# First part of 567 segments, two backward chunks beside each flow chunk, summed one turn later

## The chip, the cores and the metric

The kernel runs on one core of one Trainium2 chip. The metric is device time in microseconds. The engines are PE (TensorE, with PEld for its weight loads), DVE (VectorE), ACT (ScalarE), POOL (GpSimd) and SP (SyncE, which here only issues transfers).

## The reference

Two graph layers over 12,500 nodes with 32 features and 400,000 edges sorted by target. The first layer (two Gaussian mixture convolutions) is not touched in its work. The second is:

```
flow_fwd = concat([x[future], x[past], edge_attr]);  flow_bwd = concat([x[past], x[future], edge_attr])
flow     = mlp(concat([flow_fwd, flow_bwd]))          # 80 -> 64 -> 64
total    = segment_sum(flow, concat([future, past]), 12500)
x        = layernorm(x + mlp(total))                  # 64 -> 64 -> 32
```

with `past = src`, `future = dst`. The edges come sorted by dst; src is random.

## The kernel before

The nodes are 98 blocks of 128. Edges are worked in segments of 512 (`CH`, four per partition), 782 in all. The program is a row of stages with a barrier between them: ordering, window tables, first convolution (with a tally of source blocks on ACT beside it), products and norms, second convolution, tables for the flow, `flow`, `backward_sums`, and the last small network.

`flow` makes 784 turns, two to a pair (u = 0 and 1), each with one segment. In turn n:

- SP (`load`, L1436) loads the segment's src, dst and attributes; POOL (`gather`, L1480) gathers a row of 128 hidden pre-activations for each edge by four indirect transfers, and sends the 512 backward rows of turn n - 1 (66 floats each: 64 hidden, a one, the source node) to `bwd_dram` by four more (`send`, L1470). Each backward row goes to the place of its source's block, so that afterwards the rows of one block lie together.
- DVE (`keys`, L1540) makes lo, m, blki, hm, srcf, the one-hots hot_s (blocks, L1558) and hot (nodes of the window, L1564), then sel, pos, miss and idx (L1577 to L1584, the places of the backward rows), then adds the forward sums of turn n - 1 to F (`add`, L1516).
- PE (`hidden`, L1662) ranks by hot_s (L689, L691), turns hot and the attributes (L1668, L1671), makes the forward sums of turn n - 1 (`forward`, L1648), completes the ranks, multiplies the attributes and the window's rows into hid_p (L1678, L1680), waits for the gather and adds its rows (L1685).
- ACT copies the turned tiles and makes the relus of turn n - 1 (L1603 to L1606).

The backward rows have to be summed by source. Their place in DRAM is split in two: rows of the first 448 segments (`EARLY_ROWS` 64 times `SQ` 7) and rows of the rest, the late part. `shared_turns` (L909) runs turns of the first part plain (c is None), and the remaining ones shared: each turn also takes one chunk of 1,024 backward rows of the first part. A chunk belongs to one block, so a part has for each block its rows / 1,024, rounded up. SP loads it (`load_sums`, L1446), DVE takes the node in its block (L1544, first thing in `keys`), makes a one-hot of 128 x 1,024 (L1573), PE sums in eight matmuls behind L1680 (`early_sums`, L1655; the trace counts two passes for each), and DVE adds the sum to F one turn later (`add_sums`, L1538). Row buffers, clo and one-hots are double (u).

The order is written out by hand with semaphores. The loads of the row buffers go by these lines (the one-hots wait for the same count, csum_done):

```python
if started(c):
    sp.wait_ge(csum_done[u], c)          # L1449, then the load into crows[u]
...
dve.wait_ge(cloaded[u], (c + 1) * 16)    # L1543, ahead of everything else of keys
...
last.then_inc(csum_done[u], 1)           # L1656, at the end of early_sums(c, u, i)
```

The late part's rows are summed by `backward_sums` after the flow, with four buffers and turns of four chunks, 196 now. Register values that an address needs are loaded from SBUF on the engine (`value_load`).

Of the kernel before, what the change touches and what calls it, by code (L numbers as in the profile page):

```python
# [18 lines left out]
FP32 = mybir.dt.float32  # L19
# [36 lines left out]

SEGS = -(-E // CH)
# [3 lines left out]
EARLY_ROWS = 64  # L61
# [3 lines left out]
EARLY_EP, LATE_EP = EA1 // EARLY_ROWS, EB // EARLY_ROWS  # L65
# [59 lines left out]
def build(nc, x, src, dst, ea16, ea3, w, out):  # L125
    ctx = ExitStack()
    with ctx:
# [3 lines left out]
        def sem(name):  # L131
# [10 lines left out]
        NCT, NCS = table_chunks(CH), table_chunks(CHS)  # L142
# [20 lines left out]
        shared_rows = [Z[:, shared_at + u * TS * BW:shared_at + (u + 1) * TS * BW].rearrange("p (t w) -> p t w", t=TS) for u in range(2)]  # L163
        shared_at += 2 * TS * BW
        shared_hot = [Z[:, shared_at + u * CHS:shared_at + (u + 1) * CHS].rearrange("p (t w) -> p t w", t=TS) for u in range(2)]
        shared_at += 2 * CHS
        jump = Z[:, shared_at:shared_at + NB1]
        first = [sb(f"first{k}", [P, NB1]) for k in range(2)]
# [12 lines left out]
        thr, thr_h = sb("thr", [P, NT]), sb("thr_h", [P, NT])  # L181
        below = [sb(f"below{k}", [P, NT]) for k in range(2)]
# [35 lines left out]
             lower_b, upper_b, first[1], jump, ea16_copied, tables_in, qp_stored, (off_s, blk_s, less_first_s, shared_rows, shared_hot), *by_target)  # L218
# [308 lines left out]
def flow_tables(nc, tag, below, begin, jump, col, ones, tab_i, tab_f, row_off, row_blk, to_row, loops, wt, wh, bias_h, wn2_h, ident,  # L527
# [3 lines left out]
    ch, CQ = CHS, table_chunks(CHS) // P  # L531
# [5 lines left out]
    with ExitStack() as own:  # L537
# [42 lines left out]
        def _(dve):  # L580
            link = chained(dve, vec)
            nc.vector.tensor_scalar(below[:, 0:NB1], below[:, 0:NB1], float(EARLY_EP), 0.5, ALU.add, ALU.mult).then_inc(halved, 1)
# [41 lines left out]
        @block.tensor  # L624
        def _(pe):
            pe.wait_ge(halved, 1)
            nc.tensor.matmul(total_p[:, 0:NB1], ones[0:EARLY_ROWS, :], below[0:EARLY_ROWS, 0:NB1], start=True, stop=True)
            nc.tensor.matmul(late_p[:, 0:NB1], ones[EARLY_ROWS:P, :], below[EARLY_ROWS:P, 0:NB1],
                             start=True, stop=True).then_inc(totals, 1)
# [306 lines left out]
def gmm_sums(nc, go, tag, edge_rows, table, K, with_count, mu, nis, k0, Z, col2, row_off, row_lower, row_upper, row_shift,  # L936
# [4 lines left out]
    with ExitStack() as own:  # L941
# [80 lines left out]
        def _(dve):  # L1022
# [6 lines left out]
            if tally is not None:  # L1029
                nc.vector.memset(src_f[EARLY_ROWS:P, LATE_EP:EARLY_EP], float(PAD)).then_inc(late_end, 1)  # L1030
# [54 lines left out]
        def _(act):  # L1085
# [299 lines left out]
def flow(nc, go, tag, s_src, s_dst, s_ea16, qp_dram, bwd_dram, PQ, F, wt, ident, col, col2, ones, ones_b,  # L1385
# [3 lines left out]
    with ExitStack() as own:  # L1389
# [32 lines left out]
        crow_off, crow_blk, cless_first, crows, chot = shared  # L1422
        clo = two("clo", [P, TS])
        cloaded, clo_ready, chot_ready, csum_done, cadded = (sem2(n) for n in (
            "cloaded", "clo_ready", "chot_ready", "csum_done", "cadded"))
        jump_row = own.enter_context(nc.sbuf_tensor(f"{tag}_jump_row", [1, T, NB], FP32))
        spare = two("spare", [P, T])
        begin_row = own.enter_context(nc.sbuf_tensor(f"{tag}_begin_row", [1, T, NB], FP32))
        INIT = 12
# [3 lines left out]
        def _(sp):  # L1433
# [68 lines left out]
        def _(dve):  # L1502
            begin, link = looped(dve, vec, 7)
            nc.vector.tensor_copy(begin_row[:, :, :], first[0:1, 0:NB].unsqueeze(1).to_broadcast([1, T, NB])).then_inc(init, 1)
            nc.vector.tensor_copy(jump_row[:, :, :], jump[0:1, 0:NB].unsqueeze(1).to_broadcast([1, T, NB])).then_inc(init, 1)
            for u in range(2):
                nc.vector.memset(ea[u][:, :, :], 0.0).then_inc(init, 1)
                dve.wait_ge(init, 4 * u + 3)
# [7 lines left out]
            def add(i, u, c):  # L1516
# [3 lines left out]
                if c is not None:  # L1520
                    dve.wait_ge(cadded[u], c + 1)
# [10 lines left out]
            def add_sums(c, u, i):  # L1532
                b = dve.value_load(crow_blk[0:1, bass.ds(2 * c + u, 1)], min_val=0, max_val=NB)
                dve.wait_ge(csum_done[u], c + 1)
                j, v = before(i, u)
                dve.wait_ge(added[v], 2 * j + 2)
                f = F[:, bass.ds(b * P, P)]
                nc.vector.tensor_tensor(f, f, sum_p[u][0:FW, P:2 * P], ALU.add).then_inc(cadded[u], 1)  # L1538

            def keys(i, u, c=None):  # L1540
                begin(i, u)
                if c is not None:
                    dve.wait_ge(cloaded[u], (c + 1) * 16)  # L1543
                    nc.vector.tensor_scalar(clo[u][:, :], crows[u][:, :, BW - 1], cless_first[:, bass.ds(2 * c + u, 1)],  # L1544
                                            None, ALU.add).then_inc(clo_ready[u], 1)
# [39 lines left out]
                if started(i) or u:  # L1585
                    add(*before(i, u), None if c is None or not (started(c) or u) else before(c, u)[0])
# [4 lines left out]
            shared_turns(dve, loops, keys, finish, lambda: dve.wait_ge(tables_in, 3 * 16))  # L1591
# [33 lines left out]
        def _(pe):  # L1625
# [3 lines left out]
                             start=True, stop=True, skip_group_check=True)  # L1629
# [11 lines left out]
            def forward(i, u, c=None):  # L1641
# [3 lines left out]
                if c is not None:  # L1645
                    pe.wait_ge(cadded[u], c + 1)
# [4 lines left out]
            def early_sums(c, u, i):  # L1651
                pe.wait_ge(chot_ready[u], c + 1)
                pe.wait_ge(added[u], 2 * i)
                for j in range(TS):
                    last = nc.tensor.matmul(sum_p[u][0:FW, P:2 * P], crows[u][:, j, 0:FW], chot[u][:, j, :], start=(j == 0), stop=(j == TS - 1))  # L1655
                last.then_inc(csum_done[u], 1)  # L1656

            def jump_ahead():
                nc.tensor.matmul(rank_p[:, 0:T * NB], ones[0:1, :], jump_row[:, :, :].rearrange("p t b -> p (t b)"),
                                 start=False, stop=True, skip_group_check=True)  # L1660

            def hidden(i, u, c=None):  # L1662
# [9 lines left out]
                if started(i) or u:  # L1672
                    forward(*before(i, u), None if c is None or not (started(c) or u) else before(c, u)[0])
# [8 lines left out]
                if c is not None:  # L1682
                    early_sums(c, u, i)
# [213 lines left out]
```

## Time and profile before

| | |
|---|---|
| median of 3 runs | 16753.43 us (16750.78 to 16758.37) |
| the profiled execution | 16736.94 us, span 16735.1 us |
| busy | PE 10113.7, PEld 7755.0, DVE 8764.4, ACT 3230.9, POOL 12067.0 us |
| granted clock of PE | 0.732 in the mean |
| flow, plain turns | about 8300 to 12890 us of the span |
| flow, shared turns | about 12890 to 16325 us |
| backward_sums | about 16325 to 16675 us |

Times within a row are microseconds unless marked ns. A group's "idle before" is time in which the engine stood still just ahead of these instructions, with what ended it. "PEclk" 1.00 is 2.4 GHz and 0.50 is 1.2 GHz. SPq rows are the issues of transfers.

### The profile page before, as it was taken

How to read it: one execution, taken by the hardware profiler on the slowest of the kernel's cores; microseconds unless marked ns; L12 is line 12 of the kernel's file. 1: busy time of each engine (PE TensorE's matmuls, PEld its weight loads, DVE VectorE, ACT ScalarE, POOL GpSimd, SP SyncE). 2: the span in 40 equal slices, each digit the busy share in tenths (PEclk: the TensorE clock that was granted, in tenths of full speed). 3: DMA queues.
4: the chain of work that ended last, by engine and by line, in shares of the span. 5: the costliest groups of instructions: out<-in, count | busy, mean ns of one | idle time of the engine just before them, and what ended most of it. 6: DMA issues, size and time to landing. Idle time of an engine off the chain costs nothing. (4 is left out here: it accounts for less than half of the span.)

```text
span 16735.1 us, 272557 instructions
## 1 busy us (share of the span) xinstructions
PE 10113.7 (60%) x48596; PEld 7755.0 (46%) x48596; DVE 8764.4 (52%) x25571; ACT 3230.9 (19%) x9671; POOL 12067.0 (72%) x12772
## 2 busy tenths in 40 slices
PE   4555555554454555445566666666666777777779
PEld 3444444444444444444444444444444555555558
DVE  5555555556555555555544444444444555555557
ACT  1222222222000000000222222222222222222221
POOL 6777777774777777777477777777777777777770
PEclk6666666666555555555688888888888999999999
DMA  2111111113111111111111111111112333333334
GB/s 42 16 16 16 16 15 15 15 15 74 15 15 15 15 15 15 15 15 15 27 43 43 43 43 43 43 43 43 43 43 48 69 69 69 69 69 69 69 67 131
DMA packets 1866496, 653.67 MB, mean 39 GB/s; under 512 B 1596508, under 2 KB 1697084, under 8 KB 1865662
## 3 DMA queue, kind: packets, MB, share of 16 engines
q0 software_dynamic: 401952, 415.23, 11.3%
q1 hardware_dynamic: 1462264, 236.31, 9.0%
q10 hardware_dynamic: 2246, 1.77, 0.1%
q8 instruction: 11, 0.18, 0.0%
q14 instruction: 23, 0.19, 0.0%
HBM read 535.79 MB, written 149.80 MB: 41 GB/s over the span
## 5 line engine op out<-in xcount | busy, mean ns | idle before, releaser
L1125 PE MATMUL conv_agg<-conv_wx,conv_hot 128*128 128x193 f32 (+1 forms) x12544 | 3962.2, 491 | 3955.0 <-DVE conv_wx L1049 3955.0
L1125 PEld LDWEIGHTS conv_agg<-conv_wx,conv_hot 128*128 128x128 f32 x12544 | 3283.8, 309 | 4633.1 <-DVE conv_wx L1049 3490.5
L1475 POOL DMA_INDIRECT backward_rows<-flow_bwd,flow_idx x3136 | 3079.5, 982 | 959.5 <-issue 956.3
L1015 POOL DMA_INDIRECT conv_rows<-h_rows,conv_srci x3136 | 2959.6, 944 | 1047.1 <-issue 920.0
L1486 POOL DMA_INDIRECT flow_qp<-qp_rows,flow_srci x3136 | 2998.7, 956 | 963.1 <-issue 796.8
L1015 POOL DMA_INDIRECT conv_rows<-in_x,conv_srci x3136 | 2963.4, 945 | 995.3 <-issue 941.4
L1685 PE MATMUL flow_hid_p<-flow_qp,ident 128*128 128x512 f32 x1568 | 1061.0, 764 | 1576.1 <-DMA flow_qp<-qp_rows,flow_srci 1574.4
L1041 DVE TENSOR_TENSOR Z<-Z,conv_agg 64x193 f32 (+1 forms) x1568 | 519.0, 331 | 2829.6 <-PE conv_agg L1125 2825.9
L1049 DVE TENSOR_TENSOR conv_wx<-conv_rows,conv_wgt_p 128x768 f32<-128x768 f32 (+1 forms) x1568 | 1392.6, 888 | 474.6 <-DMA conv_rows<-h_rows,conv_srci 341.2
L1617 ACT ACTIVATE flow_hot_t<-flow_hot_p 128x512 f32<-128x512 f32 x784 | 468.1, 597 | 6053.4 <-PE flow_hot_p L1668 6053.4
L1097 ACT ACTIVATE conv_wgt_p<-conv_logw 128x24 f32<-128x24 f32 (+1 forms) x1568 | 301.3, 192 | 6378.8 <-DVE conv_logw L1076 6378.8
L1648 PE MATMUL flow_sum_p<-flow_hot,flow_fwd 128*65 128x128 f32 x6272 | 982.1, 307 | 841.8 <-ACT flow_fwd L1603 841.8
L1648 PEld LDWEIGHTS flow_sum_p<-flow_hot,flow_fwd 128*65 128x65 f32 x6272 | 776.4, 155 | 1061.2 <-issue 847.7
L1073 DVE TENSOR_TENSOR conv_hot<-conv_col_p,conv_lo 128x512 f32<-128x512 f32 x1568 | 1078.8, 688 | 3.7 <-ACT conv_lo L1090 2.7
L1685 PEld LDWEIGHTS flow_hid_p<-flow_qp,ident 128*128 128x128 f32 x1568 | 260.7, 209 | 1727.8 <-DMA flow_qp<-qp_rows,flow_srci 1726.4
L1680 PEld LDWEIGHTS flow_hid_p<-flow_pq_win,flow_hot_t 128*128 128x128 f32 x6272 | 843.8, 195 | 433.9 <-issue 433.9
L1577 DVE TENSOR_TENSOR flow_sel<-flow_rank_p,flow_hot_s 128x392 f32<-128x392 f32 x784 | 439.4, 560 | 1093.4 <-PE flow_rank_p L691 1093.0
L1678 PE MATMUL flow_hid_p<-wc,flow_ea_t 128*128 128x512 f32 x1568 | 963.8, 700 | 0.0
L1680 PE MATMUL flow_hid_p<-flow_pq_win,flow_hot_t 128*128 128x128 f32 x6272 | 829.7, 275 | 0.0
L1526 DVE TENSOR_TENSOR YHF<-YHF,flow_sum_p 65x64 f32 x784 | 170.1, 217 | 1210.8 <-issue 780.2
L1584 DVE TENSOR_TENSOR flow_idx<-flow_pos,flow_miss 128x4 int32<-128x4 f32 x784 | 128.1, 163 | 1257.7 <-DMA backward_rows<-flow_bwd,flow_idx 1257.5
L1655 PE MATMUL flow_sum_p<-Z 128*65 128x128 f32 x5344 | 637.9, 273 | 0.0
(313 smaller groups left out, 14261.0 us busy)
## 6 DMA issues: line engine op xcount, KB each, us to landing
Z<-backward_rows SPq DMA_DIRECT2D x334, 264.0 KB
bwd_rows<-backward_rows SPq DMA_DIRECT2D x196, 264.0 KB
conv_rows<-in_x,conv_srci POOLq DMA_INDIRECT x3136, 2.4
conv_rows<-h_rows,conv_srci POOLq DMA_INDIRECT x3136, 2.4
flow_qp<-qp_rows,flow_srci POOLq DMA_INDIRECT x3136
backward_rows<-flow_bwd,flow_idx POOLq DMA_INDIRECT x3136
conv_srci<-edges_src SPq DMA_DIRECT2D x1568, 2.0 KB
conv_dsti<-edges_dst SPq DMA_DIRECT2D x1568, 2.0 KB
```

The costliest lines, as they stand in the source:

```text
L1015: pool.indirect_dma_start(out=rows[u][:, j, :], out_offset=None, in_=table[:, :], in_offset=bass.IndirectOffsetOnAxis(ap=srci[u][:, j:j + ...
L1041: nc.vector.tensor_tensor(z, z, agg[u][0:HW, 0:W], ALU.add).then_inc(added[u], 1)
L1049: nc.vector.tensor_tensor(wx[u][:, :, 0:K * C].rearrange("p t (k c) -> p t k c", c=C), rows[u][:, :, :].unsqueeze(2).to_broadcast([P, T, K ...
L1073: nc.vector.tensor_tensor(hot[u][:, :, :], col2_p[:, bass.ds(shift, P)].unsqueeze(1).to_broadcast([P, T, P]), lo[u][:, :].unsqueeze(2).to_ ...
L1125: last = nc.tensor.matmul(agg[u][:, 0:W], hot[u][:, j, :], wx[u][:, j, :], start=(j == 0), stop=(j == T - 1))
L1475: pool.indirect_dma_start(out=bwd_dram[:, :], out_offset=bass.IndirectOffsetOnAxis(ap=idx[u][:, j:j + 1].bitcast(U32), axis=0), in_=bwd[u] ...
L1486: pool.indirect_dma_start(out=qp[u][:, j, :], out_offset=None, in_=qp_dram[:, :], in_offset=bass.IndirectOffsetOnAxis(ap=srci[u][:, j:j + ...
L1648: last = nc.tensor.matmul(sum_p[u][0:FW, 0:P], fwd[u][:, j, :], hot[u][:, j, :], start=(j == 0), stop=(j == T - 1))
L1655: last = nc.tensor.matmul(sum_p[u][0:FW, P:2 * P], crows[u][:, j, 0:FW], chot[u][:, j, :], start=(j == 0), stop=(j == TS - 1))
L1678: nc.tensor.matmul(hid_p[u][:, :], ea_t[u][:, :], wt["wc"][:, :, :].rearrange("p t h -> p (t h)"), start=True, stop=False)
L1680: nc.tensor.matmul(hid_p[u][:, j * 2 * H:(j + 1) * 2 * H], hot_t[u][:, j, :], pq_win[u][:, :], start=False, stop=False, skip_group_check=True)
L1685: nc.tensor.matmul(hid_p[u][:, :], ident[:, :], qp[u][:, :, :].rearrange("p t h -> p (t h)"), start=False, stop=True).then_inc(hid_done[u], 1)
```

## The change

The first part gets 567 segments (`EARLY_ROWS` 81). Each shared turn takes two chunks (h = 0 and 1) in place of one: four row buffers, four clo, four one-hots (now tiles of their own), two loads a turn. The one-hots are made at the end of `keys`, and PE sums the chunks of turn n in turn n + 1 (`before(c, u)`); DVE adds the two sums in that turn's successor. The partition of the tally changes with the parts (96 and 32 partitions), some small tiles move into YHF, the chunk tables hold 640 entries in place of 512, and the row that jumps the ranks to the late part is copied in the middle of the flow in place of its start.

```diff
-EARLY_ROWS = 64
+EARLY_ROWS = 81
+TALLY_ROWS = 96
...
-EARLY_EP, LATE_EP = EA1 // EARLY_ROWS, EB // EARLY_ROWS
+EARLY_EP, LATE_EP = EA1 // TALLY_ROWS, EB // (P - TALLY_ROWS)
...
-        NCT, NCS = table_chunks(CH), table_chunks(CHS)
+        NCT, NCS = table_chunks(CH), shared_chunks()
...
             def load_sums(c, u):
-                off = sp.value_load(crow_off[0:1, bass.ds(2 * c + u, 1)], min_val=0, max_val=EA1)
                 if started(c):
                     sp.wait_ge(csum_done[u], c)
                     plain(sp, go)
-                sp.dma_start(crows[u].rearrange("p t w -> p (t w)"),
-                             bwd_dram[bass.ds(off, CHS), :].rearrange("(p t) w -> p (t w)", t=TS)).then_inc(cloaded[u], 16)
+                for h in range(2):
+                    off = sp.value_load(crow_off[0:1, bass.ds(4 * c + 2 * u + h, 1)], min_val=0, max_val=EA1)
+                    sp.dma_start(crows[2 * u + h].rearrange("p t w -> p (t w)"),
+                                 bwd_dram[bass.ds(off, CHS), :].rearrange("(p t) w -> p (t w)", t=TS)).then_inc(cloaded[u], 16)
...
             def add_sums(c, u, i):
-                b = dve.value_load(crow_blk[0:1, bass.ds(2 * c + u, 1)], min_val=0, max_val=NB)
-                dve.wait_ge(csum_done[u], c + 1)
+                w, v = before(c, u)
+                dve.wait_ge(csum_done[v], w + 1)
                 j, v = before(i, u)
                 dve.wait_ge(added[v], 2 * j + 2)
-                f = F[:, bass.ds(b * P, P)]
-                nc.vector.tensor_tensor(f, f, sum_p[u][0:FW, P:2 * P], ALU.add).then_inc(cadded[u], 1)
+                for h in range(2):
+                    b = dve.value_load(crow_blk[0:1, bass.ds(4 * w + 2 * (1 - u) + h, 1)], min_val=0, max_val=NB)
+                    if h:
+                        dve.wait_ge(cadded[u], 2 * (c + u) - 1)
+                    f = F[:, bass.ds(b * P, P)]
+                    nc.vector.tensor_tensor(f, f, sum_p[u][0:FW, (h + 1) * P:(h + 2) * P], ALU.add).then_inc(cadded[u], 1)
 
             def keys(i, u, c=None):
                 begin(i, u)
                 if c is not None:
-                    dve.wait_ge(cloaded[u], (c + 1) * 16)
+                    dve.wait_ge(cloaded[u], (c + 1) * 32)
...
-                if c is not None:
-                    if started(c) or u:
-                        k, v = before(c, u)
-                        add_sums(k, v, before(i, u)[0])
-                    dve.wait_ge(clo_ready[u], c + 1)
-                    if started(c):
-                        dve.wait_ge(csum_done[u], c)
-                    nc.vector.tensor_tensor(chot[u], cols_p[:, P:2 * P].unsqueeze(1).to_broadcast([P, TS, P]),
-                                            clo[u][:, :].unsqueeze(2).to_broadcast([P, TS, P]), ALU.is_equal).then_inc(chot_ready[u], 1)
+                if c is not None and started(c):
+                    add_sums(*before(c, u), before(i, u)[0])
...
                 if started(i) or u:
-                    add(*before(i, u), None if c is None or not (started(c) or u) else before(c, u)[0])
+                    add(*before(i, u), None if c is None or not started(c) else before(c, u)[0])
+                if c is not None:
+                    dve.wait_ge(clo_ready[u], 2 * c + 2)
+                    if started(c):
+                        dve.wait_ge(csum_done[u], c)
+                    for h in range(2):
+                        nc.vector.tensor_tensor(chot[2 * u + h][:, :, :], cols_p[:, P:2 * P].unsqueeze(1).to_broadcast([P, TS, P]),
+                                                clo[2 * u + h][:, :].unsqueeze(2).to_broadcast([P, TS, P]), ALU.is_equal).then_inc(chot_ready[u], 1)
...
             def early_sums(c, u, i):
-                pe.wait_ge(chot_ready[u], c + 1)
                 pe.wait_ge(added[u], 2 * i)
-                for j in range(TS):
-                    last = nc.tensor.matmul(sum_p[u][0:FW, P:2 * P], crows[u][:, j, 0:FW], chot[u][:, j, :], start=(j == 0), stop=(j == TS - 1))
-                last.then_inc(csum_done[u], 1)
+                w, v = before(c, u)
+                for h in range(2):
+                    pe.wait_ge(chot_ready[v], 2 * w + 1 + h)
+                    for j in range(TS):
+                        last = nc.tensor.matmul(sum_p[u][0:FW, (h + 1) * P:(h + 2) * P], crows[2 * v + h][:, j, 0:FW],
+                                                chot[2 * v + h][:, j, :], start=(j == 0), stop=(j == TS - 1))
+                last.then_inc(csum_done[v], 1)
```

## Rows read from the trace of the kernel before

**Rows 1.** Windows: microseconds busy (instructions) of each engine, granted clock, DMA, GB/s.

```profile
8800.00:12400.00 3600.00, 2402.21 (x11662) 1599.57 (x11660) 1461.23 (x4944) 757.25 (x2472) 2738.20 (x2827) 0.83 0.19 43
13200.00:15600.00 2400.00, 1760.75 (x11541) 1327.82 (x11540) 1319.09 (x4000) 506.19 (x1652) 1825.77 (x1884) 0.96 0.31 69
16350.00:16700.00 350.00, 347.58 (x3097) 340.23 (x3096) 271.13 (x393) 65.53 (x198) 0.00 (x0) 1.00 0.52 143
4400.00:7600.00 3200.00, 1601.69 (x5128) 1345.77 (x5126) 1744.12 (x5127) 300.96 (x1282) 2418.70 (x2564) 0.50 0.14 15
```

**Rows 2.** Groups of the shared part, 13200 to 15600: count, busy, mean, idle before.

```profile
L1475 POOL DMA_INDIRECT backward_rows<-flow_bwd,flow_idx x942 | 925.1, 982 | 287.5 <-issue 287.5
...
L1573 DVE TENSOR_TENSOR Z<-flow_cols_p,flow_clo 128x1024 f32<-128x1024 f32 x236 | 286.1, 1212 | 0.0
L1685 PE MATMUL flow_hid_p<-flow_qp,ident 128*128 128x512 f32 x470 | 275.9, 670 | 379.0 <-DMA flow_qp<-qp_rows,flow_srci 378.8
...
L1526 DVE TENSOR_TENSOR YHF<-YHF,flow_sum_p 65x64 f32 x235 | 51.0, 217 | 348.6 <-issue 347.1 <-PE flow_sum_p L1648 1.5
...
L1584 DVE TENSOR_TENSOR flow_idx<-flow_pos,flow_miss 128x4 int32<-128x4 f32 x236 | 38.5, 163 | 480.2 <-DMA backward_rows<-flow_bwd,flow_idx 480.2
```

**Rows 3.** The page's DMA issues.

```profile
Z<-backward_rows SPq DMA_DIRECT2D x334, 264.0 KB
bwd_rows<-backward_rows SPq DMA_DIRECT2D x196, 264.0 KB
```

**Rows 4.** Timeline of two shared turns: start, duration, engine, line.

```profile
14401.96 0.10 PEld L689 LDWEIGHTS flow_rank_p<-flow_hot_s,lower_b 128*128 128x128 bf16 x1 [0.24 <-issue]
...
14404.55 1.09 PE L1648 MATMUL flow_sum_p<-flow_hot,flow_fwd 128*65 128x128 f32 x8 [1.02 <-ACT flow_fwd L1603]
...
14407.71 1.91 PE L1655 MATMUL flow_sum_p<-Z 128*65 128x128 f32 x16
...
14409.78 0.23 DVE L1544 TENSOR_SCALAR flow_clo<-Z 128x8 f32<-128x8 f32 x1 [0.41 <-issue]
...
14411.33 0.56 DVE L1558 TENSOR_TENSOR flow_hot_s<-flow_cols_p,flow_hm 128x392 bf16<-128x392 f32 x1
...
14411.65 1.12 PE L1685 MATMUL flow_hid_p<-flow_qp,ident 128*128 128x512 f32 x2 [2.03 <-DMA flow_qp<-qp_rows,flow_srci]
14411.82 0.33 SPq L1443 DMA_DIRECT2D flow_srci<-edges_src  x1
...
14412.18 0.10 PEld L689 LDWEIGHTS flow_rank_p<-flow_hot_s,lower_b 128*128 128x128 bf16 x1 [0.24 <-DVE flow_hot_s L1558]
...
14412.82 0.57 SPq L1445 DMA_DIRECT2D flow_ea<-edges_ea  x1
...
14413.15 0.28 DVE L1538 TENSOR_TENSOR YHF<-YHF,flow_sum_p 65x128 f32 x1 [0.31 <-issue]
...
14414.30 0.34 SPq L1451 DMA_DIRECT2D Z<-backward_rows  x1
...
14415.43 1.94 PE L1648 MATMUL flow_sum_p<-flow_hot,flow_fwd 128*65 128x128 f32 x8 [1.10 <-ACT flow_fwd L1603]
...
14420.73 1.91 PE L1655 MATMUL flow_sum_p<-Z 128*65 128x128 f32 x16
```

**Rows 5.** Timeline at the first shared turn.

```profile
12898.47 0.34 SPq L1451 DMA_DIRECT2D Z<-backward_rows  x1
...
12901.16 0.33 DVE L1544 TENSOR_SCALAR flow_clo<-Z 128x8 f32<-128x8 f32 x1 [1.38 <-DMA Z<-backward_rows]
```

**Rows 6.** Windows of one quiet spell and what follows.

```profile
12798.00:12801.00 3.00, 0.00 (x0) 0.00 (x0) 2.11 (x8) 0.00 (x0) 2.29 (x3) 1.00 0.18 48
12802.00:12808.60 6.60, 5.61 (x23) 4.14 (x22) 2.31 (x9) 2.15 (x7) 5.01 (x6) 0.50 0.20 41
12809.00:12818.00 9.00, 6.79 (x43) 4.69 (x41) 3.02 (x9) 2.14 (x7) 6.86 (x8) 1.00 0.19 41
```

**Rows 7.** Groups of the last stage.

```profile
L1761 PE MATMUL bwd_sum_p<-bwd_hot,bwd_rows 128*65 128x128 f32 x3136 | 345.2, 274 | 16.4 <-DVE bwd_hot L1732 16.4
```

More of the change, by code:

```diff
@@ L54, in table_chunks, with shared_chunks @@
     return -(-most_chunks(ch) // P) * P
+def shared_chunks():
+    return -(-4 * MAX_SHARED // P) * P
 SEGS = -(-E // CH)
@@ L162, in build @@
         shared_at = spare_z + 6 * NCS
[L163 to L166, printed above, removed]
+        shared_rows = [Z[:, shared_at + u * TS * BW:shared_at + (u + 1) * TS * BW].rearrange("p (t w) -> p t w", t=TS) for u in range(4)]
+        shared_at += 4 * TS * BW
         jump = Z[:, shared_at:shared_at + NB1]
-        first = [sb(f"first{k}", [P, NB1]) for k in range(2)]
+        first = [YHF[:, (NB1 - 8) * P:(NB1 - 8) * P + NB1], sb("first1", [P, NB1])]
         loops = sb("loops", [P, 12], I32)
@@ L180, in build @@
         valid = sb("valid", [P, 1])
-        thr, thr_h = sb("thr", [P, NT]), sb("thr_h", [P, NT])
-        below = [sb(f"below{k}", [P, NT]) for k in range(2)]
+        thr, thr_h = (YHF[:, NB1 * P - (n + 1) * NT:NB1 * P - n * NT] for n in range(2))
+        below = [YHF[:, NB1 * P - 3 * NT:NB1 * P - 2 * NT], sb("below1", [P, NT])]
         go = sem("waits_met")
@@ L217, in build @@
         flow(nc, go, "flow", s_src, s_dst, s_ea16, qp_dram, bwd_dram, Z, F, wt, ident, col, col2, ones, ones_b,
-             lower_b, upper_b, first[1], jump, ea16_copied, tables_in, qp_stored, (off_s, blk_s, less_first_s, shared_rows, shared_hot), *by_target)
+             lower_b, upper_b, first[1], jump, ea16_copied, tables_in, qp_stored, (off_s, blk_s, less_first_s, shared_rows), *by_target)
         backward_sums(nc, go, "bwd", bwd_dram, F, col, off_s[:, NCS:2 * NCS], blk_s[:, NCS:2 * NCS], less_first_s[:, NCS:2 * NCS], loops)
@@ L528, in flow_tables @@
                 X, PQ, F, qp_dram, tables_in, qp_stored):
-    ch, CQ = CHS, table_chunks(CHS) // P
+    ch, CQ = CHS, shared_chunks() // P
     G = P // C
@@ L581, in _ @@
             link = chained(dve, vec)
-            nc.vector.tensor_scalar(below[:, 0:NB1], below[:, 0:NB1], float(EARLY_EP), 0.5, ALU.add, ALU.mult).then_inc(halved, 1)
+            nc.vector.tensor_scalar(below[:, 0:NB1], below[:, 0:NB1], float(LATE_EP), 0.5, ALU.add, ALU.mult).then_inc(halved, 1)
             nc.vector.memset(wh[:, :], 0.0).then_inc(blank, 1)
@@ L626, in _ @@
             pe.wait_ge(halved, 1)
-            nc.tensor.matmul(total_p[:, 0:NB1], ones[0:EARLY_ROWS, :], below[0:EARLY_ROWS, 0:NB1], start=True, stop=True)
-            nc.tensor.matmul(late_p[:, 0:NB1], ones[EARLY_ROWS:P, :], below[EARLY_ROWS:P, 0:NB1],
+            nc.tensor.matmul(total_p[:, 0:NB1], ones[0:TALLY_ROWS, :], below[0:TALLY_ROWS, 0:NB1], start=True, stop=True)
+            nc.tensor.matmul(late_p[:, 0:NB1], ones[TALLY_ROWS:P, :], below[TALLY_ROWS:P, 0:NB1],
                              start=True, stop=True).then_inc(totals, 1)
@@ L1421, in flow @@
         vec, init, spare_ready = sem("vec"), sem("init"), sem("spare_ready")
-        crow_off, crow_blk, cless_first, crows, chot = shared
-        clo = two("clo", [P, TS])
+        crow_off, crow_blk, cless_first, crows = shared
+        clo = [own.enter_context(nc.sbuf_tensor(f"{tag}_clo{n}", [P, TS], FP32)) for n in range(4)]
+        chot = [own.enter_context(nc.sbuf_tensor(f"{tag}_chot{n}", [P, TS, P], FP32)) for n in range(4)]
         cloaded, clo_ready, chot_ready, csum_done, cadded = (sem2(n) for n in (
             "cloaded", "clo_ready", "chot_ready", "csum_done", "cadded"))
-        jump_row = own.enter_context(nc.sbuf_tensor(f"{tag}_jump_row", [1, T, NB], FP32))
+        begun, jump_set = sem("begun"), sem("jump_set")
         spare = two("spare", [P, T])
         begin_row = own.enter_context(nc.sbuf_tensor(f"{tag}_begin_row", [1, T, NB], FP32))
-        INIT = 12
+        INIT = 11
         block = own.enter_context(nc.Block())
@@ L1504, in _ @@
             nc.vector.tensor_copy(begin_row[:, :, :], first[0:1, 0:NB].unsqueeze(1).to_broadcast([1, T, NB])).then_inc(init, 1)
-            nc.vector.tensor_copy(jump_row[:, :, :], jump[0:1, 0:NB].unsqueeze(1).to_broadcast([1, T, NB])).then_inc(init, 1)
             for u in range(2):
                 nc.vector.memset(ea[u][:, :, :], 0.0).then_inc(init, 1)
-                dve.wait_ge(init, 4 * u + 3)
+                dve.wait_ge(init, 4 * u + 2)
                 nc.vector.memset(ea[u][:, :, EA:EA + 1], 1.0).then_inc(init, 1)
@@ L1520, in add @@
                 if c is not None:
-                    dve.wait_ge(cadded[u], c + 1)
+                    dve.wait_ge(cadded[u], 2 * (c + u))
                 dve.wait_ge(fwd_done[u], i + 1)
@@ L1542, in keys @@
                 if c is not None:
-                    dve.wait_ge(cloaded[u], (c + 1) * 16)
-                    nc.vector.tensor_scalar(clo[u][:, :], crows[u][:, :, BW - 1], cless_first[:, bass.ds(2 * c + u, 1)],
-                                            None, ALU.add).then_inc(clo_ready[u], 1)
+                    dve.wait_ge(cloaded[u], (c + 1) * 32)
+                    for h in range(2):
+                        nc.vector.tensor_scalar(clo[2 * u + h][:, :], crows[2 * u + h][:, :, BW - 1],
+                                                cless_first[:, bass.ds(4 * c + 2 * u + h, 1)], None, ALU.add).then_inc(clo_ready[u], 1)
                 dve.wait_ge(loaded[u], (i + 1) * 48)
@@ L1590, in finish, with set_jump @@
                 add(i, u, c)
-            shared_turns(dve, loops, keys, finish, lambda: dve.wait_ge(tables_in, 3 * 16))
+            def set_jump():
+                dve.wait_ge(tables_in, 3 * 16)
+                dve.wait_ge(begun, 1)
+                nc.vector.tensor_copy(begin_row[:, :, :], jump[0:1, 0:NB].unsqueeze(1).to_broadcast([1, T, NB])).then_inc(jump_set, 1)
+            shared_turns(dve, loops, keys, finish, set_jump)
         @block.scalar
@@ L1628, in _ @@
             nc.tensor.matmul(rank_p[:, 0:T * NB], ones[0:1, :], begin_row[:, :, :].rearrange("p t b -> p (t b)"),
-                             start=True, stop=True, skip_group_check=True)
+                             start=True, stop=True, skip_group_check=True).then_inc(begun, 1)
             def rank(i, u):
@@ L1645, in forward @@
                 if c is not None:
-                    pe.wait_ge(cadded[u], c + 1)
+                    pe.wait_ge(cadded[u], 2 * (c + u))
                 for j in range(T):
@@ L1651, in early_sums @@
             def early_sums(c, u, i):
-                pe.wait_ge(chot_ready[u], c + 1)
                 pe.wait_ge(added[u], 2 * i)
-                for j in range(TS):
-                    last = nc.tensor.matmul(sum_p[u][0:FW, P:2 * P], crows[u][:, j, 0:FW], chot[u][:, j, :], start=(j == 0), stop=(j == TS - 1))
-                last.then_inc(csum_done[u], 1)
+                w, v = before(c, u)
+                for h in range(2):
+                    pe.wait_ge(chot_ready[v], 2 * w + 1 + h)
[3 more added lines that the diff above has]
+                last.then_inc(csum_done[v], 1)
             def jump_ahead():
-                nc.tensor.matmul(rank_p[:, 0:T * NB], ones[0:1, :], jump_row[:, :, :].rearrange("p t b -> p (t b)"),
+                pe.wait_ge(jump_set, 1)
+                nc.tensor.matmul(rank_p[:, 0:T * NB], ones[0:1, :], begin_row[:, :, :].rearrange("p t b -> p (t b)"),
                                  start=False, stop=True, skip_group_check=True)
@@ L1672, in hidden @@
                 if started(i) or u:
-                    forward(*before(i, u), None if c is None or not (started(c) or u) else before(c, u)[0])
+                    forward(*before(i, u), None if c is None or not started(c) else before(c, u)[0])
                 complete(i, u)
@@ L1682, in hidden @@
                 if c is not None:
-                    early_sums(c, u, i)
+                    if started(c) or u:
+                        early_sums(c, u, i)
                 pe.wait_ge(gathered[u], (i + 1) * 16 * T)
```

14 lines of the change are left out of this document (7 added, 7 removed).

## The prediction

> **What bounds the kernel now.** I read the windows by stage first. In the plain part of the flow stage and in its shared part GpSimd is busy for the same 76% of the time, while TensorE goes from 67% to 73% and VectorE from 41% to 55% [rows 1]. So the question is what sets the length of one turn (512 edges). The groups of the shared part answer it: 942 sends in 2400 us are 235.5 turns of 10.19 us [rows 2]. GpSimd issues eight indirect transfers a turn, at 1825.77 / 1884 = 0.969 us in the mean [rows 1] with 287.5 / 942 = 0.305 us ahead of each [rows 2]: 8 x 1.274 = 10.19 us. Nothing else is in its way, so GpSimd's issue is the turn, and the plain part, at the same share of busy time, has the same turn. The other engines wait for it: TensorE 379.0 / 235 = 1.61 us a turn ahead of L1685, for the gather, VectorE 480.2 / 236 = 2.03 us a turn ahead of L1584, for an earlier send [rows 2]. The last stage, with no GpSimd work, is TensorE busy for 99% at the full clock [rows 1].
>
> **What the change makes of the counts.** The edge list of the reference has 400,000 rows, 98 blocks of 128 source nodes. Today the late part has 334 segments, 170,624 rows, 1,741 a block: two chunks of 1,024 for each, 196 [rows 3]. Afterwards it has 215 segments, 109,696 rows, 1,119 a block: still two chunks for each (one for the short last block), 195, rounded to 196 by turns of four. So the last stage keeps its length. Counting the drawn source ids gives the same 196 and 195, and 293 and 298 chunks for the first part. The flow stage keeps its 784 turns. The shared ones go from 334 [rows 3] to 214: pairs of turns are numbered 0 to 391, 567 segments rounded up fill pairs 0 to 283, pair 284 stands between, and 107 are left. As a plain turn costs what a shared one costs, 120 turns turned plain save nothing. The shared turns have 428 places for 298 chunks. The change has nothing to gain from its counts, and its cost is that of 214 heavier turns.
>
> **What the change adds to a shared turn, as work.** TensorE: eight more sums, 1.91 us [rows 4]; 10.19 - 1.61 + 1.91 = 10.49 us. At the full clock alone: L689 at 14401.96 to the end of the sums at 14409.62 is 7.66, with the 0.54 from L1685 to L689 8.20 us [rows 4], and with 1.91 more 10.11. VectorE: 0.23 for a second L1544, 1.21 for a second L1573, 0.28 for a second L1538 and one more register load, half of the 347.1 / 235 = 1.48 us that two of them take ahead of L1526 [rows 2, 4]: 2.46 us against 2.03 of slack, 10.6 us; between a half and all of the 0.41 us ahead of L1544 may be hidden behind the new one-hots, which leaves 10.2 to 10.4. By work alone a turn would be 10.2 to 10.6 us: 0 to 90 us over 214 turns. SP gets one more issue (0.34 us) and has room.
>
> **What the change makes wait.** This is the step that decides. The chunk loaded for turn n is summed in turn n + 1. There are two sets of row buffers, as before, and load_sums for turn n + 2 still waits for csum_done of its own parity, which now counts up only at the end of early_sums in turn n + 1. Today it counts up in turn n itself. The trace shows the sums ending at 14409.62 and VectorE starting the next turn's keys at 14409.78 [rows 4]: the load of turn n + 2 can now be issued only at the moment at which its rows are wanted. VectorE waits for cloaded as the first act of keys, ahead of lo, hot_s and hot, so everything of the turn queues behind that load: the rank, the transposes, ScalarE's copies, forward, and then the very sums that release the next load. It is a closed loop of one turn:
>
> - Sums done to SP's first issue: 0.17 (as from L1685 to L1443) and 0.91 for the value load, which stands behind the wait (the end of L1445 at 14413.39 to L1451 at 14414.30) [rows 4]. Issue 0.34, a second value load 0.91, then issue to VectorE's start on the landed rows 2.69 (12898.47 to 12901.16) [rows 5]. Together 5.02 us. That the second load lands as fast as one alone is my assumption; in the other bound it queues for a further 1 us.
> - Keys: L1544 at 14409.78 to the end of hot_s at 14411.89 is 2.11, and 0.23 for the second clo [rows 4]: 2.34 us.
> - hot_s to L689: 0.29 us. L689 to the first sum at full clock: 14401.96 to 14407.71, 5.75 us [rows 4].
> - Two chunks of sums: 3.82 us.
>
> The loop is 5.02 + 2.34 + 0.29 + 5.75 + 3.82 = 17.22 us, against GpSimd's 10.19. GpSimd is then never late: it idles some 7 us a turn, and gathers land long before L1685.
>
> **The clock of TensorE.** In the loop TensorE does nothing for 7.65 us a turn but L1685 (1.12). The rows show what a quiet spell does: no matmul from 12798 to 12801, then 12802 to 12808.6 at a granted clock of 0.50 (1.2 GHz), then 1.00 (2.4 GHz) again [rows 6]. A stage that is half idle every turn, the second convolution, stays at 0.50 throughout [rows 1]. A turn whose front part fell into such a spell took 14412.18 to 14420.73, 8.55 instead of 5.75 us [rows 4]: 20.02 us for the loop. With the sums at 1.2 GHz too, at 1.94 / 1.09 of their time [rows 4], it is 23.0. The quiet spell is twice that of the row and stands right ahead of the front part, so I take 2.5 of the 2.8 us in the mean, and 19.7 us a turn. The bounds are 17.2 and 23.0.
>
> The Trainium skill speaks to this in TensorE: Matmul & The Clock Gate, section HAM oscillation: a wait for a transfer in each tile of a loop makes every tile start at the low clock. By that rule alone each turn has the slow front, 20.02 us and 18,840 us in all; without it 17.22 us and 18,240. The plain part of the flow, with waits each turn and a mean clock of 0.83 [rows 1], stands between the two.
>
> **The sum.** All shared turns but the first pair wait: 212 turns. 212 x (19.7 - 10.19) = 2,016 us. The other edits are small: six operations over 396 elements and two reductions over twice as many grow by a quarter, some 990 elements, 1.2 us by L1573's 1.21 for 1,024 [rows 2], an estimate; the tally's passes get 4% shorter and lie beside GpSimd, whose 76% pace a convolution as they do the flow [rows 1]; the copy of the jump row moves from the start to the middle, under 1 us; the wider tables land long before they are wanted. Each is within 2 us, whatever hides it. The profiled execution took 16,736.9 us (span 16,735.1); with 2,016 and 1 that is 18,754. The median of the runs lies 16.5 us above that execution: 18,770 us.
>
> **Rivals.**
> - A, the load is hidden: cloaded comes early enough, and only work counts. For it: SP is idle nearly always and a load lands in 2.7 us. Against it: the release comes at the end of the sums, at which the keys start today. Turns of 10.2 to 10.6 us: 16,750 to 16,840 us. Chance 0.08.
> - B, TensorE stays at 1.2 GHz through the sums too: turns of 23 us and more, 16,753 + 212 x 12.8 = 19,470 us or above. For it: the second convolution's 0.50; against it: about 10 us of dense matmuls a turn, after which the rows show a rise. Chance 0.05.
> - C, on the other side: the last stage shrinks with its rows. If 215 / 334 of 196 chunks were left, 70 fewer of 345.2 / 196 = 1.76 us [rows 7] would save 123 us, 16,630 us, if the turns also stayed at 10.19. It decides once a block's late rows fit 1,024; at 1,119 they don't. Chance 0.03.
> - The forecast, turns of 17.2 to 23.0 us: chance 0.84.
>
> **How the numbers follow.** 17.2 us a turn give 16,753 + 212 x 7.0 = 18,240, 23.0 give 19,470. With 1 us for the second load's queue either way of the middle, and a little below for a part of the keys that overlaps, the range is 18,180 to 19,450 and leaves out somewhat under 0.2 (A, B, C). A difference under 0.2% (34 us) can't be told from none in this kernel. Faster takes C, 0.03; same takes the lower third of A, 0.03; slower the rest, 0.94.
>
> **What would show it.** In the changed kernel's shared part: the same 8 indirect transfers a turn but a period near 19.7 us; VectorE's longest wait ahead of L1544's successor, for the rows of the load, about 6 to 8 us a turn, where today that wait is nil; TensorE's wait ahead of L1685 gone, and one ahead of L689 for hot_s in its place; SP's load issued right behind the last sum; GpSimd with some 9 us idle a turn; 428 loads of 264 KB; 196 chunks in the last stage; a granted clock of 0.7 to 0.85 in place of 0.96. The prediction is wrong if VectorE's wait at the head of a turn is under 2 us, if the shared period is under 12, or if the last stage has fewer chunks.

## The result and the profile after

The changed kernel takes 18924.46 us (median of 4 runs, 18911.04 to 18935.9) against 16752.1 before: 1.1299 times as long, 95% interval 1.1284 to 1.1313. The profiled execution has a span of 18933.7 us. The forecast was 18,770, 154 us below, with a range of 18,180 to 19,450.

Windows of the changed kernel: a piece of the plain part, one of the shared part, one of the last stage (columns as in [rows 1]).

```profile
8800.00:12400.00 3600.00, 2406.09 (x11665) 1601.79 (x11664) 1459.85 (x4944) 756.93 (x2471) 2738.32 (x2827) 0.83 0.19 43
...
14600.00:17800.00 3200.00, 1984.14 (x10146) 1496.49 (x10147) 1115.93 (x3131) 334.52 (x1092) 1209.08 (x1248) 0.69 0.19 48
18530.00:18880.00 350.00, 347.57 (x3069) 339.42 (x3068) 268.40 (x387) 65.17 (x197) 0.00 (x0) 0.99 0.53 142
```

The plain part and the last stage are what they were [rows 1]: the plain part still makes 2827 indirect transfers in 3600 us, turns of 10.19 us. In the shared part GpSimd is busy for 38% in place of 76%, VectorE for 35% in place of 55%, and TensorE's granted clock is 0.69 in place of 0.96. No engine is near its limit in busy time. The page's issues of the two loads:

```profile
Z<-backward_rows SPq DMA_DIRECT2D x428, 264.0 KB, 3.0
bwd_rows<-backward_rows SPq DMA_DIRECT2D x196, 264.0 KB
```

428 loads are 214 shared turns, 196 are the chunks of the last stage, both as counted ahead. The groups of the shared part, 14600 to 17800:

```profile
L1481 POOL DMA_INDIRECT backward_rows<-flow_bwd,flow_idx x624 | 612.4, 981 | 1795.5 <-ACT flow_bwd L1621 1632.2 <-issue 163.4
...
L1672 PE MATMUL flow_sum_p<-flow_chot,Z 128*65 128x128 f32 x4992 | 570.5, 273 | 0.0
...
L1595 DVE TENSOR_TENSOR flow_chot<-flow_cols_p,flow_clo 128x1024 f32<-128x1024 f32 x312 | 366.5, 1215 | 0.0
...
L1705 PE MATMUL flow_hid_p<-flow_qp,ident 128*128 128x512 f32 x312 | 159.8, 594 | 0.0
...
L693 PE MATMUL flow_rank_p<-flow_hot_s,lower_b 128*128 128x392 bf16 x157 | 79.8, 508 | 1060.3 <-DVE flow_hot_s L1568 1060.3
...
L1554 DVE TENSOR_SCALAR flow_clo<-Z 128x8 f32<-128x8 f32 x314 | 57.8, 229 | 1601.3 <-DMA Z<-backward_rows 1601.3
...
L1531 DVE TENSOR_TENSOR YHF<-YHF,flow_sum_p 65x64 f32 x156 | 33.9, 217 | 253.9 <-PE flow_sum_p L1663 253.9
```

The same two instructions before the change, the first clo and the first pass of the rank (13200 to 15600):

```profile
L1544 DVE TENSOR_SCALAR flow_clo<-Z 128x8 f32<-128x8 f32 x235 | 62.3, 265 | 48.8 <-issue 48.8
...
L689 PE MATMUL flow_rank_p<-flow_hot_s,lower_b 128*128 128x392 bf16 x235 | 82.8, 353 | 0.0
```

624 sends in 3200 us are 156 turns of 20.5 us, where [rows 2] gave 10.19. A send takes 981 ns and a pass of the sums 273 ns, as before. The first pass of the rank takes 508 ns, where it took 353. Most of the added time is idle time: 1601.3 / 157 = 10.2 us a turn ahead of L1554 (L1544 before, with no wait for a load), for the load, 1060.3 / 157 = 6.8 us ahead of the rank at L693, for hot_s, and 1795.5 / 156 = 11.5 us ahead of GpSimd's sends. TensorE's wait for the gather (L1705, before L1685 in [rows 2]) is nil. One turn of it, from the timeline:

```profile
16005.77 3.66 PE L1672 MATMUL flow_sum_p<-flow_chot,Z 128*65 128x128 f32 x32
...
16009.27 1.02 PE L1705 MATMUL flow_hid_p<-flow_qp,ident 128*128 128x512 f32 x2
...
16010.45 1.53 SPq L1457 DMA_DIRECT2D Z<-backward_rows  x2
...
16014.95 0.37 DVE L1554 TENSOR_SCALAR flow_clo<-Z 128x8 f32<-128x8 f32 x2 [10.15 <-DMA Z<-backward_rows]
...
16016.39 0.56 DVE L1568 TENSOR_TENSOR flow_hot_s<-flow_cols_p,flow_hm 128x392 bf16<-128x392 f32 x1
...
16017.00 0.51 PE L693 MATMUL flow_rank_p<-flow_hot_s,lower_b 128*128 128x392 bf16 x1 [6.71 <-DVE flow_hot_s L1568]
...
16024.58 1.71 PE L1699 MATMUL flow_hid_p<-flow_pq_win,flow_hot_t 128*128 128x128 f32 x8
...
16026.12 3.66 PE L1672 MATMUL flow_sum_p<-flow_chot,Z 128*65 128x128 f32 x32
```

Read it as a circle. The sums end at 16009.43; SP, which waited for them, issues two loads; the rows are there at 16014.95; hot_s ends at 16016.95; the rank starts at 16017.00; the next sums start at 16026.12, 20.35 us after the last ones. The clock in the same turn:

```profile
16010.50:16015.80 5.30, 0.00 (x0) 0.00 (x0) 0.78 (x5) 0.00 (x0) 0.48 (x1) 0.99 0.48 123
16016.00:16025.40 9.40, 7.48 (x27) 5.22 (x28) 6.11 (x15) 2.15 (x7) 3.00 (x4) 0.50 0.03 8
16026.00:16032.00 6.00, 4.64 (x37) 3.81 (x35) 0.00 (x0) 0.00 (x0) 4.15 (x5) 1.00 0.19 45
```

No matmul in the 5.3 us, then 9.4 us at 1.2 GHz, then 2.4 GHz for the sums. The stretch from the rank to the sums, called the front part from here on, lies almost wholly in the 1.2 GHz. It is the pattern of [rows 6], and it comes in nearly every turn: the 508 ns of L693 above are the mean of 157, and one pass took 0.51 us in this turn.

### The profile page after: what moved, and what is told of

Read it like the earlier page. It is cut to its first block and busy times, and to the rows that moved or that the text cites. A ratio compares the mean times of both kernels' runs of the same rounds, so it can differ in the third digit from the quotient of the medians.

```text
span 18933.7 us, 276754 instructions
## 1 busy us (share of the span) xinstructions
PE 11166.6 (59%) x50068; PEld 8471.3 (45%) x50068; DVE 8913.2 (47%) x25851; ACT 3211.0 (17%) x9671; POOL 12065.4 (64%) x12772
## 5 line engine op out<-in xcount | busy, mean ns | idle before, releaser
L1705 PE MATMUL flow_hid_p<-flow_qp,ident 128*128 128x512 f32 x1568 | 1072.6, 772 | 1317.0 <-DMA flow_qp<-qp_rows,flow_srci 1315.6
L1663 PE MATMUL flow_sum_p<-flow_hot,flow_fwd 128*65 128x128 f32 x6272 | 1180.9, 349 | 817.0 <-ACT flow_fwd L1618 815.6
L1663 PEld LDWEIGHTS flow_sum_p<-flow_hot,flow_fwd 128*65 128x65 f32 x6272 | 937.0, 180 | 1075.1 <-issue 800.1
L1699 PEld LDWEIGHTS flow_hid_p<-flow_pq_win,flow_hot_t 128*128 128x128 f32 x6272 | 1000.1, 227 | 554.3 <-issue 554.3
L693 PE MATMUL flow_rank_p<-flow_hot_s,lower_b 128*128 128x392 bf16 x784 | 355.8, 454 | 1445.4 <-DVE flow_hot_s L1568 1445.4
L1697 PE MATMUL flow_hid_p<-wc,flow_ea_t 128*128 128x512 f32 x1568 | 1171.6, 839 | 0.0
L1554 DVE TENSOR_SCALAR flow_clo<-Z 128x8 f32<-128x8 f32 x428 | 78.8, 229 | 2165.4 <-DMA Z<-backward_rows 2165.4
L1699 PE MATMUL flow_hid_p<-flow_pq_win,flow_hot_t 128*128 128x128 f32 x6272 | 953.6, 303 | 0.0
L693 PEld LDWEIGHTS flow_rank_p<-flow_hot_s,lower_b 128*128 128x128 bf16 x784 | 90.2, 115 | 1818.5 <-DVE flow_hot_s L1568 1624.1
L1705 PEld LDWEIGHTS flow_hid_p<-flow_qp,ident 128*128 128x128 f32 x1568 | 269.1, 216 | 1416.5 <-DMA flow_qp<-qp_rows,flow_srci 1414.6
```

Source lines behind the costliest of these rows:

```text
L1663: last = nc.tensor.matmul(sum_p[u][0:FW, 0:P], fwd[u][:, j, :], hot[u][:, j, :], start=(j == 0), stop=(j == T - 1))
L1697: nc.tensor.matmul(hid_p[u][:, :], ea_t[u][:, :], wt["wc"][:, :, :].rearrange("p t h -> p (t h)"), start=True, stop=False)
L1699: nc.tensor.matmul(hid_p[u][:, j * 2 * H:(j + 1) * 2 * H], hot_t[u][:, j, :], pq_win[u][:, :], start=False, stop=False, skip_group_check=True)
L1705: nc.tensor.matmul(hid_p[u][:, :], ident[:, :], qp[u][:, :, :].rearrange("p t h -> p (t h)"), start=False, stop=True).then_inc(hid_done[u], 1)
```

## The experiments

"Before" in each run is the kernel before, timed beside it: 16745 us for the late wait, the summing in the turn that loaded, the one chunk and the ten extra matmuls, and 16737 us for the other four. Beside the changed kernel it took 16752, so differences to the changed kernel's 18924 are good to some 15 us. The edits are shown shortened.

**The wait for the load at the end of keys.**

```diff
 def keys(i, u, c=None):
-    if c is not None: dve.wait_ge(cloaded[u], ...); clo h = 0, 1
...
     add(...)
     if c is not None:
+        dve.wait_ge(cloaded[u], ...); clo h = 0, 1
         one-hots h = 0, 1
```

> The changed kernel with one edit: VectorE's wait for the loaded rows, and the two small operations that read them, stand at the end of keys, right ahead of the one-hots, in place of its head. Theory L (the load that is released only by the sums of turn n + 1 and awaited at the head of turn n + 2 closes the loop): the load then has some 9 us more to land, the loop is open and only work counts, turns of 10.2 to 10.6 us, 16,750 to 16,850 us. Rival W (the weight of two chunks on TensorE and VectorE, or of their transfers, makes the 20.5 us turn): the work is the same, so the time stays near 18,920 us. A time in between says that the release still binds in part.

Measured: 16773.93 us, 1.0017 of before (1.0007 to 1.0026). All but 22 to 29 us of the loss is gone with the two chunks, the late sums and the late release all in place. Window, groups and timeline of it:

```profile
14200.00:16000.00 1800.00, 1548.45 (x11354) 1249.12 (x11353) 1263.67 (x3491) 373.51 (x1219) 1353.71 (x1397) 1.00 0.38 95
```

```profile
L1481 POOL DMA_INDIRECT backward_rows<-flow_bwd,flow_idx x700 | 687.2, 982 | 234.0 <-issue 229.1 <-DMA flow_ea<-edges_ea 4.9
...
L1704 PE MATMUL flow_hid_p<-flow_qp,ident 128*128 128x512 f32 x348 | 178.1, 594 | 0.0
```

```profile
15001.21 1.53 SPq L1457 DMA_DIRECT2D Z<-backward_rows  x2
...
15006.48 0.37 DVE L1588 TENSOR_SCALAR flow_clo<-Z 128x8 f32<-128x8 f32 x2
...
15006.88 3.66 PE L1671 MATMUL flow_sum_p<-flow_chot,Z 128*65 128x128 f32 x32
...
15010.37 1.02 PE L1704 MATMUL flow_hid_p<-flow_qp,ident 128*128 128x512 f32 x2
...
15010.56 0.56 DVE L1563 TENSOR_TENSOR flow_hot_s<-flow_cols_p,flow_hm 128x392 bf16<-128x392 f32 x1
...
15020.82 1.02 PE L1704 MATMUL flow_hid_p<-flow_qp,ident 128*128 128x512 f32 x2
```

700 / 4 = 175 turns in 1800 us, 10.29 us each. The loads are still issued only behind the sums (15001.21, just after those that end at about 15000.2), but their rows are wanted at 15006.48. Now TensorE has no wait ahead of L1704 for the gather, and the trace shows VectorE waiting for no other engine and no transfer beyond 0.1 us a turn: its own work and its register loads make 10.3 us. GpSimd's eight transfers need 10.19 of them. The granted clock is 1.00. That is rival A's condition and its price, 10.2 to 10.6 us.

**Summing in the turn that loaded.**

```diff
-        w, v = before(c, u)      # early_sums, add_sums
+        w, v = c, u
...
+    one-hots h = 0, 1            # between add_sums and sel, as in the kernel before
```

> The changed kernel with the summing one turn later undone: the one-hots are made in the middle of keys and TensorE sums both chunks in the turn that loaded them, two chunks a turn, 214 shared turns and a first part of 567 segments kept. Theory L: the release comes a turn earlier, turns of 10.2 to 10.7 us (TensorE's 10.49 or VectorE's 10.6 may show), 16,750 to 16,870 us. Rival W: near 18,920 us as before.

Measured: 17025.06 us, 1.017 (1.0153 to 1.0187), above my 16,870. The loop is open here too, but a turn takes 1800 / 157 = 11.46 us. Its waits say why (us in total over 157 turns, times, longest):

```profile
PEld flow_rank_p L702 <- DVE flow_sel L1587: 179.1, 157, 1.2
...
DVE YHF L1546 <- PE flow_sum_p L1672: 149.4, 81, 2.5
```

The one-hots, 2.4 us, stand ahead of sel, TensorE's second rank pass (L702) waits for sel, and VectorE in turn for TensorE's sums. VectorE doesn't wait for the load at the head of keys. The kernel of the first experiment, with the one-hots at the end of keys, is 17025 - 16774 = 251 us faster, 1.2 us a turn. The two also differ in the turn of the sums and in the place of the wait, so that the 251 us are the one-hots' place alone is read from these waits and was not run by itself. It was the release that came along with it that cost ten.

**One chunk a turn, still one turn later.**

```diff
-    for h in range(2):           # loads, clo, one-hots, sums, adds
+    for h in range(1):
```

> The changed kernel with one chunk in each shared turn, still summed one turn later and still awaited at the head of keys, 214 shared turns. It leaves out the sums of the first part's chunks beyond the first 213, about a third of its backward rows. Theory L: the loop stays closed and only its terms shrink: load 5.5 to about 4.1 us, keys 2.0 to 1.8, sums 3.7 to 1.8, front 9.1: turns near 16.8 us and 18,150 us. Rival W: half the weight is that of the kernel before, turns of 10.19 us and 16,750 us.

Measured: 18218.42 us (one run). 2800 / 164 = 17.1 us a turn, and VectorE's wait is still there:

```profile
DVE flow_clo L1554 <- DMA Z<-backward_rows: 1330.4, 165, 8.5
```

With one chunk in each turn, as in the kernel before, the time stays 1,470 us above it. The weight of two chunks accounts for 18924 - 18218 = 706 us, 3.3 us a turn, and that only since its load and its sums lie in the loop: in the first experiment the same weight costs 0.1 us a turn.

**The sums at the head of TensorE's turn.**

```diff
 def hidden(i, u, c=None):
+    if c is not None and (started(c) or u): early_sums(c, u, i)
     rank(i, u)
...
-    if c is not None and (started(c) or u): early_sums(c, u, i)
     pe.wait_ge(gathered[u], ...)
```

> The changed kernel with the sums of the previous turn's chunks moved on TensorE from behind L1699 to the head of hidden, ahead of the rank. VectorE still waits for the load at the head of keys. Theory L: the row buffers come free some 9 us earlier in the turn, and the sums no longer stand behind hot_s of their own turn, so the loop is open from its other end: turns of 10.3 to 10.9 us, 16,780 to 16,900 us. Rival (a wait for a load at the head of keys costs its 5.5 us of latency wherever the release stands): turns of 15 us and more, above 17,750 us.

Measured: 16786.01 us, 1.0028 (1.0017 to 1.0039); 1400 / 135 = 10.37 us a turn, and L1554 has no idle time:

```profile
L1481 POOL DMA_INDIRECT backward_rows<-flow_bwd,flow_idx x540 | 530.5, 982 | 183.7 <-issue 183.7
...
L1554 DVE TENSOR_SCALAR flow_clo<-Z 128x8 f32<-128x8 f32 x270 | 48.6, 227 | 0.0
```

The wait stands where it stood, at the head of keys, and costs nothing when the release is early. So neither the wait's place nor the release's alone is at fault, but the two together.

**Offsets ahead of SP's wait.**

```diff
+    offs = [sp.value_load(...) for h in range(2)]
     if started(c): sp.wait_ge(csum_done[u], c)
     for h in range(2):
-        off = sp.value_load(...)
         sp.dma_start(...)
```

> The changed kernel with both register loads of the offsets on SP ahead of the wait for the sums, in place of behind it. Theory L, by its terms: each of the two loads of 0.85 to 0.9 us leaves the loop, 212 x 1.75 = 370 us less, 18,550 us; between 18,500 and 18,650. Rival W: SP is idle for most of a turn, no change from 18,920 us.

Measured: 18554.48 us, 1.1084 (1.1067 to 1.11): 370 us less, 1.75 us a turn, as much as the expectation had. Sums, loads and clo of it:

```profile
16009.36 3.66 PE L1672 MATMUL flow_sum_p<-flow_chot,Z 128*65 128x128 f32 x32
...
16013.26 0.87 SPq L1457 DMA_DIRECT2D Z<-backward_rows  x2
...
16017.07 0.37 DVE L1554 TENSOR_SCALAR flow_clo<-Z 128x8 f32<-128x8 f32 x2 [8.90 <-DMA Z<-backward_rows]
```

From the end of the sums at 16013.02 to the first issue it is 0.24 us, where it was 1.02, and the two issues take 0.87 in place of 1.53. So the two register loads took 0.78 + 0.66 = 1.44 us of the path, 0.7 us each and not 0.87. The remaining 0.3 us is what TensorE's front part got shorter by, as less of it falls under the low clock: L1697 and L1699 are busy for 1.93 + 1.42 us a turn, where they were for 2.04 + 1.66. That the total met the expectation is in part luck. SP, idle for most of a turn, was on the path all the same.

**TensorE kept busy in the quiet spell.**

```diff
     matmul L1705 (the gather's rows)
+    if c is not None:
+        for _ in range(10):      # and 15 in the second run
+            nc.tensor.matmul(ea_p[:, P:3 * P], ident[:, :], col2[:, :], start=True, stop=True, skip_group_check=True)
```

> The changed kernel with ten matmuls of 128 x 256 (about 0.55 us each at full clock, 5.5 us in all) into an unused part of a PSUM bank, behind the gather's matmul of each shared turn, where TensorE waits 6.7 us for hot_s. Nothing reads them. Theory L with the clock as its second part: TensorE is busy in what was the quiet spell, the granted clock goes to 1.00, the front part from the rank to the sums goes from 9.1 to about 6.1 us, turns of 17.2 to 17.7 us, 18,240 to 18,340 us. Rival: the front part is slow for another reason (VectorE's added sums hold forward): the time stays at 18,920 us or gets longer.

Measured: 18814.35 us (one run), 110 us less where about 600 were expected. The rank, the extra matmuls and forward of one turn:

```profile
16017.11 4.48 PE L1709 MATMUL flow_ea_p<-col,ident 128*128 128x256 f32 x20
...
16024.43 0.34 PE L693 MATMUL flow_rank_p<-flow_hot_s,lower_b 128*128 128x392 bf16 x1 [2.84 <-DVE flow_hot_s L1568]
...
16027.85 1.97 PE L1663 MATMUL flow_sum_p<-flow_hot,flow_fwd 128*65 128x128 f32 x8 [1.09 <-ACT flow_fwd L1618]
```

The extra matmuls took 4.5 us and left 2.8 us with nothing. The low clock came later, not never: the granted clock was 1.00 until 16025.5, 1.1 us after the rank's start, then 0.50 for some 7 us. The rank ran at the full rate, forward still took 1.97 us. I had sized the filling too small, with 0.55 us for each matmul where it took 0.45. The second run filled the rest.

> As the run with ten extra matmuls a turn, with fifteen: at the 0.45 us of each that was measured they fill 6.7 us, so that next to nothing of the quiet spell is left. Theory L with the clock: the front part then runs at the full clock in (nearly) all turns, 6.0 to 6.3 us in place of 8.3 to 9.1, turns of 17.3 to 17.8 us, 18,260 to 18,370 us. Rival: the low clock comes from the front part's own sparse matmuls, and stays: 18,800 us.

Measured: 18433.35 us (one run), 491 us below the changed kernel; my range ended at 18,370. Windows over the spell and the front part behind it:

```profile
16016.00:16022.00 6.00, 6.00 (x29) 5.14 (x28) 1.03 (x7) 0.00 (x0) 2.53 (x3) 1.00 0.57 140
16022.80:16028.70 5.90, 4.49 (x31) 3.39 (x32) 3.31 (x11) 2.15 (x7) 1.50 (x2) 1.00 0.02 6
```

In this turn all is at 2.4 GHz, the front part takes 16022.86 to 16028.73, 5.9 us, and the loop 17.5. The mean is 1400 / 77 = 18.2 us, since some turns still fall, as forward shows (279 ns in the first experiment, 427 in the changed kernel):

```profile
L1663 PE MATMUL flow_sum_p<-flow_hot,flow_fwd 128*65 128x128 f32 x616 | 100.5, 316 | 85.2 <-ACT flow_fwd L1618 85.2
```

So the low clock is worth 3.0 us of the 20.5 us turn where it is wholly gone, and this run took back 2.3 us in the mean, by doing more work, not less.

**A first part of 588 segments.**

```diff
-EARLY_ROWS = 81
+EARLY_ROWS = 84                  # with the wait at the end of keys and the offsets first
```

> The version that waits for the load at the end of keys, with the register loads ahead of SP's wait, and a first part of 588 segments (84 rows of 7). The ids give 348 chunks for the first part (386 places) and 132 for the late part in place of 195. The last stage gets 64 chunks of 1.76 us shorter, 113 us; the 194 shared turns stay at 10.29 us. 16,774 - 113 = 16,660 us, 0.5% below the kernel before (16,745). Rival: the turns get longer with more chunks that are not padding: no gain, 16,770 us.

Measured: 16668.6 us, 0.996 (0.9946 to 0.9973): the fastest of all, 69 us below the kernel before, and 44 us short of the 113 us that the last stage gave. Its last stage:

```profile
L1780 PE MATMUL bwd_sum_p<-bwd_hot,bwd_rows 128*65 128x128 f32 x2112 | 232.9, 274 | 15.2 <-DVE bwd_hot L1751 15.2
```

2112 / 16 = 132 chunks, 64 fewer than before at the same 1.76 us: 113 us. The 194 shared turns take 1400 / 135.5 = 10.33 us, 0.14 more than before, which gives back 27 us; where the other 17 go, no row here shows. The 567 segments of the change don't reach this step: they have 196 chunks, as before.

## Why the prediction came out as it did

- **The counts**: 214 shared turns, 428 loads, 196 chunks at the end, no gain from any of them. Right, by the rows of the profile after.
- **The bound before, and that plain and shared turns cost the same**: right: 2827 transfers in 3600 us [rows 1] are turns of 10.19 us in the plain part too. No run takes work from GpSimd, so that its issue is the bound rests on the rows. A second chunk on TensorE and VectorE at 0.1 us a turn, in the first experiment, agrees with it.
- **The closed loop**: right. It was shown by opening it from either end: the wait moved (16,774) and the release moved (16,786) each take away all but some 30 to 50 us of 2,180.
- **Its terms**, in us, forecast and the turn shown above: sums 3.82 and 3.66; sums to rows 5.02 and 5.52; keys and hot_s to the rank 2.63 and 2.05; front part 8.25 and 9.12. Sum 19.7 and 20.35, and 20.5 in the mean. Times 212 the difference to the mean is 170 us, against a miss of 154. The errors have both signs: 0.7 us too much in the sums and the keys, 1.4 too little in the load and the front part. That the total came within 0.8% is in part luck.
- The step that missed most is the term for **the clock**. I took 2.5 of the 2.8 us that a low spell had cost in [rows 4]. It costs 9.12 - 5.75 = 3.4 here: the low spell of the row ended before L1680, which ran in 1.07 us in that turn, and here it covers L1699 as well (1.71 us). What I took as the bound of the front part, 8.55, was none. The rule of the Trainium skill (TensorE: Matmul & The Clock Gate, HAM oscillation), that a long enough wait for a transfer in each tile makes each tile start at the low clock, agrees with the trace: 0.50 from 16016 to 16025.4 in this turn, a mean of 0.69 in the shared part. The 18,840 us that I had worked out for a slow front in every turn were nearer than my 18,770.
- **The load** took 0.5 us more than forecast, within the 1 us that I had kept for the second load's queue. From the second issue to VectorE's start it is 3.3 us in the turn above, where I had read 2.69 from one turn. With one chunk a turn, in the third experiment, it is 2.9. So some 0.4 us belong to the second load, and the rest to my reading of a single turn.
- **What would show it**: VectorE's wait at the head was forecast at 6 to 8 us and is 10.2. VectorE works for 7.2 us of the 20.5, and of the 13.3 us left 10.2 gather at this one place. The largest other wait is 1.6 us, for forward. I had counted too little of the turn as waiting for the load. GpSimd's idle time, forecast at 9, is 12.8, of which 10.5 stand ahead of the first send and the rest between its transfers. The granted clock of 0.69 lies just under the 0.7 to 0.85 named.
- **Rival A** had the right price for the open loop, 10.2 to 10.6 us, but its condition, a release early enough, did not hold. **B** had the sums at 1.2 GHz: they ran at 2.4 (273 ns a pass). **C** did not come: the late part's blocks stayed above 1,024 rows.

## What to carry to other kernels

When work is moved one turn later, follow the buffers that it reads: with two sets and a wait at the head of the turn, the release that moved one turn closed the loop between "free", "load" and "wanted", and the turn became the sum of everything on it. Look for the earliest instruction that waits for the load. If its result is wanted only at the end of the turn, moving that one wait can be enough: it gave back 2,150 of 2,180 us here. A third set of buffers was not run. And count chunks by block, rounded up, before a part is made smaller: 334 to 215 segments saved none of them, 21 fewer saved 64.

## What the runs showed of the hardware

- In one turn with 10 extra matmuls, TensorE had 2.8 us without work, then 1.1 us of the front part at a granted clock of 1.00, and then some 7 us at 0.50. With 15 extra matmuls most turns had no low spell. That kernel does 30 more passes a turn and was 2.6% faster than the one that does none (one run).
- A register load on SP took 0.7 to 0.8 us of the path (0.78 and 0.66 in the turn shown), though SP is idle nearly always.
- Two loads of 264 KB, issued 1.2 us apart, were usable on VectorE 3.3 us after the second issue; one alone after 2.9 us (one turn each).
